# Causal self attention in batches of two units: max products and their reductions placed by tables

### What is the reference?

```python
def _rel_bias(emb, qlen, klen):
    rp = jnp.arange(klen)[None, :] - jnp.arange(qlen)[:, None]
    bucket = jnp.where(rp < 0, jnp.minimum(-rp, MD - 1), jnp.minimum(rp, MD - 1) + MD)
    return emb[bucket].transpose(2, 0, 1)
...
causal = jnp.where(jnp.arange(Tt)[None, :] > jnp.arange(Tt)[:, None], -jnp.inf, 0.0)
sb = _rel_bias(dec_rel_self, Tt, Tt) + causal[None]
...
scores = jnp.einsum('bhqd,bhkd->bhqk', q, k) / jnp.sqrt(jnp.asarray(hd, xq.dtype))
attn = jax.nn.softmax(scores + bias[None], axis=-1)
out = jnp.einsum('bhqk,bhkd->bhqd', attn, v)
...
y = y + _mha(yn, yn, dec_sa_in_w, ..., sb)
y = y + _mha(_ln(y, ...), memory, ...)
y = y + (jax.nn.relu(_ln(y, ...) @ dec_ff1_w.T + dec_ff1_b) @ dec_ff2_w.T + dec_ff2_b)
```

### Which lines change?

The units of each group are given by letters (F far, B the block before, D, E, K, L the four blocks of the diagonal) in another order, in batches of two. Max products are counted singly: `MAX_BEFORE` says how many stand before each of the four score tiles of a batch and behind them; `REDUCED_BEFORE` says how many reductions VectorE makes before each bias addition and behind them. The max products of the next slot begin in the fifth batch instead of the seventh. The first slot has tables of its own. `mp` is four single banks instead of two double ones. SyncE's order is another: the row of group 2 is sent in its own slot, after the load of the next slot, instead of ahead of the last store of the slot before; the row of group 3 follows the second store. One more piece of the bias table is loaded in each slot. Sums and their inverses move into an existing tile. In the diff, `places` pairs each entry of a table with one tile.

```diff
-SELF_ORDER = ((0, 2, 3, 1),
-              (2, 4, 1, 6, 0, 3, 7, 5),
-              (6, 10, 3, 7, 4, 11, 1, 8, 0, 9, 2, 5),
-              (5, 12, 15, 0, 1, 3, 2, 13, 8, 14, 10, 11, 7, 9, 6, 4))
-STEPS_FROM = 12
-STEPS_PER_UNIT = (2, 2, 1, 0, 2, 0, 1, 0, 2, 1, 1, 1, 2, 0, 2, 1, 1, 0, 2, 1,
-                  1, 2, 1, 1, 2, 1, 2, 0, 1, 1, 1, 2, 1, 0, 1, 1, 1, 2, 0, 1)
-INVERSE_AT = 4
-OPENING_STEPS = 16
-OPENING_PER_UNIT = (3,) * 8 + (2, 2, 0, 0)
+SELF_ORDER = ('DEKL', 'FBLKFDFE', 'FFFDFBFKLFFE', 'FFLDFFFFFEFBFKFF')
+BATCHES = ((2, 2), (2, 2, 2, 2), (2, 2, 2, 2, 2, 2), (2, 2, 2, 2, 2, 2, 2, 2))
+SLOTS = 4
+MAX_FROM = 4
+OPENING_MAX = 28
+MAX_BEFORE = ((0, 0, 0, 4, 0), (0, 0, 0, 1, 1), (0, 0, 2, 2, 0), (0, 0, 0, 0, 1), (2, 2, 0, 2, 0), (0, 1, 1, 2, 0),
+              (0, 0, 4, 2, 0), (0, 1, 0, 2, 0), (1, 0, 2, 1, 0), (0, 0, 4, 0, 0), (0, 3, 0, 1, 0), (2, 1, 2, 1, 0),
+              (0, 2, 2, 0, 0), (1, 0, 0, 3, 1), (2, 0, 3, 0, 1), (1, 1, 0, 3, 0), (0, 0, 2, 2, 0), (1, 0, 4, 0, 0),
+              (1, 1, 1, 1, 0), (0, 0, 1, 2, 0))
+REDUCED_BEFORE = ((0, 0, 1, 0, 3), (0, 1, 1), (0, 0, 2, 0, 2), (0, 0, 1), (5, 1, 0), (4,), (2, 1, 3), (0, 3, 0),
+                  (2, 2, 0), (0, 0, 4), (3, 0, 1), (6,), (0, 2, 0, 0, 2), (5,), (6,), (1, 1, 3), (0, 3, 1),
+                  (4, 0, 1), (4,), (0, 1, 1, 0, 1))
+OPENING_MAX_BEFORE = ((3, 1, 1, 2, 0), (4, 2, 0, 0, 0), (0, 2, 1, 4, 3), (4, 0, 0, 2, 0), (3, 3, 1, 0, 0),
+                      (1, 2, 1, 2, 1), (3, 0, 3, 2, 0), (2, 0, 0, 2, 0), (3, 3, 0, 2, 1), (0, 5, 0, 0, 4),
+                      (1, 0, 1, 2, 0), (2, 1, 1, 1, 0), (0, 2, 1, 1, 0), (2, 2, 0, 2, 0), (0, 1, 0, 2, 3),
+                      (1, 2, 0, 2, 0), (1, 3, 0, 0, 2), (0, 0, 0, 4, 0), (2, 3, 2, 1, 1), (0, 3, 0, 4, 0))
+OPENING_REDUCED_BEFORE = ((4, 0, 3, 0, 0), (6, 0, 0), (4, 2, 0, 2, 2), (3, 3, 0), (7, 0, 0), (7,), (5, 2, 1),
+                          (4, 0, 0), (9, 0, 0), (0, 6, 3), (2, 2, 0), (5,), (0, 1, 1, 0, 2), (6,), (6,), (4, 1, 0),
+                          (3, 0, 3), (0, 1, 3), (9,), (0, 5, 0, 1, 1))
+INVERSE_AT = 1
...
+def self_batches():
+
+    out, u = [], 0
+    for size in itertools.chain(*BATCHES):
+        out.append(range(u, u + size))
+        u += size
     return out
...
-def self_steps_at(NU, NM):
-
-    usual, opening = [[] for _ in range(NU)], [[] for _ in range(NU)]
-    a = 0
-    for j, count in enumerate(STEPS_PER_UNIT):
-        d, u = (1, STEPS_FROM + j) if STEPS_FROM + j < NU else (0, STEPS_FROM + j - NU)
-        usual[u] += [(d, a + i) for i in range(count)]
-        a += count
-    assert a == NM
-    a = OPENING_STEPS
-    for u, count in enumerate(OPENING_PER_UNIT):
-        opening[u] += [(0, a + i) for i in range(count)]
-        a += count
-    assert a == NM
-    begun = sum(len(x) for x in usual[STEPS_FROM:])
-    u0 = len(OPENING_PER_UNIT)
-    for a in range(begun):
-        opening[u0 + a * (NU - u0) // begun].append((1, a))
-    return usual, opening
+def self_max_products():
+
+    return list(itertools.chain(*([TURN] if m is TURN else [m + (h,) for h in range(2)] for m in self_max_steps())))
+
+
+def self_max_at(counts, start, NX):
+
+    out, x = [[] for _ in counts], start[1]
+    for j in itertools.chain(range(start[0], len(counts)), range(start[0])):
+        for count in counts[j]:
+            out[j].append([divmod(x + i, NX) for i in range(count)])
+            x += count
+        if j + 1 == len(counts):
+            x -= NX if start[0] else 0
+    return out
...
+    begun = sum(sum(MAX_BEFORE[j]) for j in range(MAX_FROM, NJ))
+    first_max = next(x for x in heads_of_max if products[x][0] >= 2 * TT)
+    usual, opening = self_max_at(MAX_BEFORE, (MAX_FROM, NX), NX), self_max_at(OPENING_MAX_BEFORE, (0, OPENING_MAX), NX)
+    usual_reduced = self_max_at(REDUCED_BEFORE, (MAX_FROM, NX), NX)
+    opening_reduced = self_max_at(OPENING_REDUCED_BEFORE, (0, OPENING_MAX), NX)
+    assert opening[NJ - 1] and OPENING_MAX + sum(map(sum, OPENING_MAX_BEFORE)) == NX + begun
...
+    def emptied(i):
+
+        return i - NST if i >= NST else max(e for e in range(NTL) if e % NST == i) - NTL
+
+    def following(n, j, left):
+
+        if j + 1 < NJ:
+            return [(n, i) for u in batches[j + 1] for i in tiles_of[u]]
+        return [(n + 1, i) for u in batches[0] for i in tiles_of[u]] if left else []
+
+    def places(n, left, places_of, ahead):
+
+
+        for i, places_here in enumerate(places_of):
+            yield [(n + d if d else n, x) for d, x in places_here if left >= d], ahead[i:i + 1]
...
-        mp = [k.ps(f"{name}_mp{i}", [P, 2, GW]) for i in range(2)]
+        mp = [k.ps(f"{name}_mp{i}", [P, GW]) for i in range(NMB)]
...
-                sp.dma_start(tb[to][:], dr["sa_T"].ap()[heads].rearrange("h p j -> p h j")).then_inc(s[f"tb{to}"], 16)
+                sp.dma_start(tb[to][:, :, P:3 * P], dr["sa_T"].ap()[heads].rearrange("h p j -> p h j")).then_inc(s[f"tb{to}"], 16)
+                sp.dma_start(tb[to][:, :, 0:P], dr["sa_T"].ap()[heads, :, 0:P].rearrange("h p j -> p h j")).then_inc(s[f"tb{to}"], 16)
...
-            for g in range(1, 3):
-                row(Step(0, 0, UNROLL), g)
+            row(Step(0, 0, UNROLL), 1)
...
             def slot(n, left):
-                if left >= 1:
-                    load(n + 1)
+                if left == 0:
+                    load_sums()
+                if is_first(n):
+                    store(n, 0)
+                    if left == 0:
+                        store_inverses()
+                    if left >= 1:
+                        load(n + 1)
+                    row(n, 2)
+                    store(n, 1)
+                    if left == 0:
+                        load_second()
+                    row(n, 3)
+                    store(n, 2)
+                    if left >= 1:
+                        row(n + 1, 0)
+                    if left >= 1:
+                        row(n + 1, 1)
+                    store(n, 3)
                 else:
-                    load_sums()
-                store(n, 0)
-                if left == 0:
-                    store_inverses()
-                row(n, 3)
-                store(n, 1)
-                if left == 0:
-                    load_second()
-                if left >= 1:
-                    row(n + 1, 0)
-                    row(n + 1, 1)
-                store(n, 2)
-                if left >= 1:
-                    row(n + 1, 2)
-                store(n, 3)
+                    if left >= 1:
+                        load(n + 1)
+                    row(n, 2)
+                    store(n, 0)
+                    if left == 0:
+                        store_inverses()
+                    store(n, 1)
+                    if left == 0:
+                        load_second()
+                    row(n, 3)
+                    store(n, 2)
+                    if left >= 1:
+                        row(n + 1, 0)
+                    if left >= 1:
+                        row(n + 1, 1)
+                    store(n, 3)
             run(sp, N, slot, UNROLL)
...
+                qb, k0, w, _, h = products[x]
+                rows = slice(0, 3 * HD)
+                pe.matmul(mp[x % NMB][:, 0:w], qs[n.par][rows, h, qb * P:(qb + 1) * P],
+                          ks[n.par][rows, h, k0:k0 + w], start=True, stop=True).then_inc(s["chunk"], 1)
...
             def slot(n, left):
-                for u in range(0, NU, 2):
-                    if isinstance(n.n, int) and n.n == 0 and u == 0:
+                for j in range(NJ):
+                    if is_first(n) and j == 0:
                         pe.wait_ge(s["init"], inits)
-                    ahead = list(after(n, u, left))
-                    for i in range(2):
-                        if ahead:
-                            scores(*ahead[i])
-                        for m, a in steps_at(n, u + i, left):
-                            max_step(m, a)
-                    values(n, u)
-                    values(n, u + 1)
+                    for maxima, ahead in places(n, left, (opening if is_first(n) else usual)[j], following(n, j, left)):
+                        for m, x in maxima:
+                            max_product(m, x)
+                        for m, i in ahead:
+                            scores(m, i)
+                    for u in batches[j]:
+                        values(n, u)
             run(pe, N, slot, UNROLL)
...
             def slot(n, left):
-                for u in range(0, NU, 2):
-                    ahead = list(after(n, u, left))
-                    for i in range(2):
-                        if ahead:
-                            bias(*ahead[i])
-                        for m, a in steps_at(n, u + i, left):
-                            reduce(m, a)
-                    if left == 0 and u == INVERSE_AT:
+                for j in range(NJ):
+                    biased = [(m, i) for m, i in following(n, j, left) if i in near]
```

(227 more changed lines are left out.)

7 lines of the change are left out of this document (4 added, 3 removed).

### What did one profiled run look like?

How to read it: one execution, slowest core, us unless ns; L and a number is a source line. 1 busy time by engine, 2 the same in 40 slices (tenths; PEclk the granted TensorE clock), 3 DMA queues, 4 the chain that set the end, 5 groups by cost and what they waited for, 6 DMA issues and landing times. The chain is left out here.

```text
span 2793.4 us, 40069 instructions
## 1 busy us (share of the span) xinstructions
PE 2702.4 (97%) x12704; PEld 1791.0 (64%) x12704; DVE 1583.1 (57%) x3827; ACT 1262.0 (45%) x2656; POOL 417.2 (15%) x497
## 2 busy tenths in 40 slices
PE   7999989999999999999999899999999999999998
PEld 6788854444444444444444378767778888888886
DVE  5554367777777777777777377567643222222211
ACT  2322113555555555555555545588833322332231
POOL 5000021000000000000000332188556000000000
PEclk9999988999999999999999999999999999999999
DMA  7656663222222222222222398555431000000000
GB/s 223 214 194 200 197 163 83 69 67 69 69 69 70 70 71 69 61 63 60 56 58 54 90 243 259 197 176 182 149 114 50 16 31 31 30 0 30 31 16 15
DMA packets 138950, 272.96 MB, mean 98 GB/s; under 512 B 24886, under 2 KB 56118, under 8 KB 133499
## 3 DMA queue, kind: packets, MB, share of 16 engines
q1 hardware_dynamic: 133530, 255.14, 31.7%
q0 software_dynamic: 5216, 15.33, 1.8%
HBM read 176.02 MB, written 99.98 MB: 99 GB/s over the span
## 5 line engine op out<-in xcount | busy, mean ns | idle before, releaser
L1302 ACT ACTIVATE sa_pr<-sa_st 128x512 f32<-128x512 f32 (+3 forms) x1280 | 611.0, 532 | 536.8 <-DVE sa_st L1365 293.8
L1268 PE MATMUL sa_ov<-sa_pr,sa_v 128*33 128x512 f32 (+3 forms) x2560 | 535.0, 539 | 0.0
L1349 DVE TENSOR_REDUCE sa_part<-sa_mp 128x1 f32<-128x512 f32 x760 | 408.3, 583 | 115.1 <-PE sa_mp L1247 114.3
L1257 PE MATMUL sa_st<-sa_q,sa_k 97*128 97x512 f32 (+3 forms) x1280 | 441.4, 413 | 17.9 <-ACT sa_pr L1302 13.5
L1257 PEld LDWEIGHTS sa_st<-sa_q,sa_k 97*128 97x128 f32 x1280 | 216.3, 189 | 319.7 <-ACT sa_pr L1302 213.0
L1247 PE MATMUL sa_mp<-sa_k,sa_q 96*128 96x512 f32 (+1 forms) x1256 | 362.0, 382 | 10.3 <-PEq L1229 5.3
L1346 DVE CUSTOM_DVE_ANT_0 sa_mp<-sa_mp,sa_ub 128x512 f32<-128x512 f32 (+1 forms) x496 | 308.4, 665 | 77.0 <-PE sa_mp L1247 72.9
L149 PE MATMUL ff_f<-sa_q,ff_w 128*128 128x512 f32 x1024 | 337.2, 390 | 3.1 <-PEq L2068 3.1
L2063 PE MATMUL ff_o<-ff_w,ca_q 128*128 128x512 f32 x1280 | 330.0, 392 | 3.7 <-DVE ca_q L2114 3.7
L2114 DVE TENSOR_TENSOR ca_q<-ca_v,ca_q 128x512 fp32r<-128x512 f32 x128 | 97.5, 762 | 379.3 <-ACT ca_q L2098 379.3
L1268 PEld LDWEIGHTS sa_ov<-sa_pr,sa_v 128*33 128x33 f32 x2560 | 122.0, 110 | 256.2 <-issue 206.6
(11 more groups left out here) (240 smaller groups left out, 3276.7 us busy)
## 6 DMA issues: line engine op xcount, KB each, us to landing
sa_q<-scratch_q SPq DMA_DIRECT2D x96, 256.0 KB, 7.7
sa_k<-scratch_k SPq DMA_DIRECT2D x96, 256.0 KB, 8.9
scratch_q<-sao_qst SPq DMA_DIRECT2D x32, 512.0 KB, 6.6
ca_q<-scratch_q SPq DMA_DIRECT2D x32, 512.0 KB, 4.6
scratch_q<-sa_q SPq DMA_DIRECT2D x28, 512.0 KB, 8.1
scratch_k<-sa_q SPq DMA_DIRECT2D x28, 512.0 KB, 5.3
sa_v<-scratch_v SPq DMA_DIRECT2D x16, 528.0 KB, 13.0
scratch_o<-sa_osb SPq DMA_DIRECT2D x128, 66.0 KB
```

Source lines behind the costliest of these rows:

```text
L1257: pe.matmul(st[bank(u, h)][:, 0:w], ks[n.par][:, h, kb * P:(kb + 1) * P], qs[n.par][:, h, g * GW + c0:(g + 1) * GW], start=True, stop=True ...
L1268: last = pe.matmul(ov[64 * h:64 * h + VW, c0:GW], vs[n.par][:, kb, h, :], pr[:, u % 4, h, 0:GW - c0], start=(u in opens), stop=(u in ends))
L1302: act.activation(pr[:, u % 4, h, 0:w], st[bank(u, h)][:, 0:w], ACT.Exp, scale=SCALE).then_inc(s["exp"], 1)
L1349: dve.tensor_reduce(to, tile, AX_X, ALU.max).then_inc(s["red"], 1)
```

### What were the times without the change?

| | before |
|---|---|
| median of three runs | 2791.2 us (2790.24 to 2792.56) |
| profiled execution | 2795.43 us, span 2793.4 us |
| TensorE matmul busy | 2702.4 us (97%) |
| VectorE busy | 1583.1 us (57%) |
| ScalarE busy | 1262.0 us (45%) |

### What happened to the run time?

The edit cost 3.4% of the run time.

| | before | after |
|---|---|---|
| median | 2791.17 us (2790.24 to 2792.56) | 2887.95 us (2882.71 to 2889.48) |
| profiled execution, span | 2793.4 us | 2885.4 us |
| granted clock, mean of the span | 0.987 | 0.961 |
| TensorE matmul busy | 2702.4 us | 2716.0 us |

The ratio is 1.034, with a 95% interval of 1.0323 to 1.0356: 97 us slower. The spans differ by 92 us.

What follows compares the result with a forecast made beforehand. Self attention was taken as bound by TensorE's stream, with only order changing. Terms: 119 us of pauses + 4 in the last slot + 10 for the clock - 40 gained = 93 us slower, 2885 us, range 2790 to 2955.

Steps and rivals of the forecast that it cites:

- The main step: Self attention: group 2's maxima row queues behind the next slot's load, so TensorE stands still; slower had chance 0.75.
- one pause in a slot: TensorE stands still about 8.5 us in each of 14 slots, 119 us, waiting for group 2's row.
- the prediction's other branch: If the small row does not queue behind the load, the 40 us gain is left: about 2750 us; faster 0.21.
- The pause for the row: At group 2's first scores: about 8.5 us in each of 14 slots, some 4 us in the last.
- The landing: Queue drains at 968.2, table piece near 969; a row behind it lands about 23.5 us after the slot's start.
- group 2's first scores: In the sixth batch, by the columns of the products after 21% of the slot: 15 us.
- the standing still: TensorE waiting for rows in self attention: 119 us over 14 slots plus some 4 us in the last.
- The lower clock: Pauses in TensorE's work have gone with a lower granted clock; 10 us added for it.
- the same whole: Cost of late rows and clock together: 119 us in 14 slots, 4 in the last, 10 for the clock.
- The gain: Singly placed max products fill waits, maxima behind bias additions release exponentials sooner: 2.5 us a slot, 40 us in 16.
- The waits of the scores' weight loads for the exponentials: TensorE in self attention: 130.9 us in 750 us before, part ordinary pipelining; the new placing should shorten them.

### Why the change was slower, and where the prediction held

**The cause.** The change made the kernel 97 us slower because transfers that TensorE's fixed program needs come too late in SyncE's order. The row of maxima of group 2, 2 KB a head, is issued behind the whole load of the next slot. With nothing else changed, that order made the old kernel 101 us slower (2893.06 us against 2792.5). Sending the row early again took 58 us off the changed kernel (2829.87 us); issuing the first half of queries and keys ahead of the bias tables as well took off another 63 us (2766.75 us), which leaves the rest of the change 24 us faster than the kernel before (2790.99 us). The three steps lead from the changed kernel back to the old one, 58 + 63 - 24 = 97 us; that they add up is no further test.

**The main step held.** The prediction said that the row would queue behind the load, land near the end of it, and hold TensorE at the first scores of group 2. The trace shows it: the row is issued at 910.08, the values' load ahead of it at 909.62 with a median of 13.3 us to landing, and TensorE goes on at 922.19, as the transfers' share falls from 1.00 to 0.16. The Trainium skill ("DMA: Bandwidth & Descriptors", section "Queues, rings and completion order") says that each DMA engine consumes the descriptors of a ring in ring order; this trace agrees, with 12 us from issue to use for 2 KB.

**A step that was missing.** The prediction knew one pause in a slot, of 8.5 us. There are two. The max products of the next slot now begin in the fifth batch, and the load of queries and keys has not landed by then: 38.1 us of matmul waits in 14 slots. Rows account for 52.0 us in 15. In a slot read in detail the first pause ends with the load (914.47) and the second with the row (922.19), 21.2 us after the load's first issue. The row lands there whether or not TensorE paused before (21.6 and 21.7 us in a slot of the two runs that had the late row and not the first pause), so the two are not to be added up as if each could be removed alone. Beginning the max products two batches later removed the earlier pause, and the waits for the rows grew to 109.8 us; the kernel became 63 us slower still (2950.85 us), some 41 us of it a cost of that shift by itself (an estimate: with the row early, and hardly a wait for a transfer left in either, 2807.91 us with the shift and 2766.75 without it). Sending the row early took off 58 us with the earlier pause in place and 143 us without it. For the same reason the prediction's other branch, about 2750 us if the row is not late, did not hold: with the row early and nothing else changed the kernel took 2829.87 us.

**Two terms that were mis-sized.** The pause for the row was put at 8.5 us a slot. Alone, in the old kernel, it was 4.1 us. The landing had been placed well: 21.3 us after the load's first issue was forecast, 21.2 to 21.7 us were measured. What was off is when TensorE gets there. The prediction put group 2's first scores 15 us after the start of the slot, which it put at 945.5; in the old kernel's trace they come 18.4 us after it:

```profile
963.92 0.85 PE L1257 MATMUL sa_st<-sa_q,sa_k 97*128 97x512 f32 x3
```

So the standing still came to 90.1 us instead of 123, with the second pause and 11.2 us in the first slot in it, neither of them forecast. The lower clock was put at 10 us; it is more. In the slot read in detail the granted clock falls from 1.00 to 0.50 (from 2.4 to 1.2 GHz) during the first pause, and eight value products take 3.04 us instead of 1.91. In the old kernel with the row late, 56.9 us of waits cost 101 us, so that 44 us came behind the pauses; in that run TensorE was busy for 104 us at the low clock, and if this work was slowed as those value products were, or by half, 39 to 52 us were lost (an estimate). The Trainium skill ("TensorE: Matmul & The Clock Gate", section "What's actually happening") says: "the default state is throttled, and activity releases the throttle." The rows agree: 0.50 holds for some microseconds after TensorE is busy again, and 1.00 comes back while it works. In the changed kernel the two edits to the transfers took away 71 us of waits (90.1 to 18.7) and 121 us of time, so about 50 us came behind the pauses there. The prediction had 133 us for the same whole: the waits were put too high and the clock too low. That these nearly cancelled, and the sum came within 3 us, is luck; the direction, and the late row behind it, are not.

**The gain was there, and smaller.** The prediction gave 40 us to the finer placing of max products and reductions. With the transfers out of the way the changed kernel is 24 us faster than the one before, although the first and the last slot still wait 17.1 us for rows. A slot takes 70.9 us instead of 73.3, 2.4 us less, close to the 2.5 that were estimated; the waits at the two ends take part of that back. The waits of the scores' weight loads for the exponentials fell by half, from 170.2 to 82.5 us between 520 and 1480 us, as the prediction had it. Other waits grew in the same stretch: those of the value products' weight loads for the exponentials from 34.7 to 72.4 us, and those of the max products' weight loads for VectorE's maxima from 20.4 to 70.2 us. Which part of the change brings the gain (the placing, the order of the units, the four single banks) was not tried.

**What stays open.** With the row early and the max products begun two batches later the kernel took 2807.91 us, 0.5% over the kernel before: the same counts with other products in each place lose what the tables gain. Which of the places matters was not tried. How the time behind the pauses divides between the low clock and engines that have to fill their buffers again was estimated, not measured.

### What carries over to other kernels?

When a schedule is moved, move its transfers with it: for each buffer that a fixed program waits on, compare the moment of use with the landing of everything that the same queue issued earlier, not with the size of the transfer. A small transfer that is ready early belongs ahead of a bulk load, and inside a load the part that is used first goes first. Where two pauses follow each other, taking away the first may only lengthen the second, so ask first what ends the second; and a pause in TensorE's work is to be priced with the slow microseconds behind it.

### What did the runs show of the hardware?

With the row alone late in the old kernel, a pause of 4.1 us a slot cost 7.2 us a slot (101 us in 14 slots). Around these pauses the granted clock was at 0.50 for 3 to 10 us, 8 us on the mean, with about 7.4 us of matmul work in it; if that work took up to twice its time, this covers the 3.1 us a slot that the pause itself does not explain (an estimate). Where a second wait follows the slowed work, as in the changed kernel, the loss is hidden in it: in the slot read in detail TensorE works at 0.50 for some 5.5 us (914.47 to about 920), comes late to the second wait, and goes on at 922.19 with the row all the same. With the max products begun later there is one pause; in the slot in which it ended at 944.41 the clock was at 0.50 until past 951 us, with no wait behind that could hide it.
